# Low pairs made ahead by duos of rows in 32 columns for half tiles 1, 5, 7, and the remainders of weight pieces 8 to 11 taken straight from SBUF

## The chip, the core and the metric

The kernel runs on one core of a Trainium2 chip. The metric is device microseconds (us) of one execution. The compute engines are TensorE (PE, and PEld for its weight loads), VectorE (DVE), ScalarE (ACT) and GpSimd (POOL); SyncE (SP) and ScalarE also start DMA transfers (SPq, ACTq in the trace), and GpSimd starts the gathers. The engines run their own instruction streams in order and meet only at semaphores.

## What is computed

A recommendation model (DLRM) on a batch of 512 rows, all in float32:

```python
dense_out = _mlp(dense, [bw0, bw1, bw2], [bb0, bb1, bb2])          # 13 -> 512 -> 256 -> 128
sparse_embeds = emb_tables[jnp.arange(26)[None, :], sparse]        # 512 x 26 x 128, gathered
features = jnp.concatenate([dense_out[:, None, :], sparse_embeds], axis=1)
inter = jnp.einsum('bnd,bmd->bnm', features, features)             # 27 x 27 per row
interacted = inter[:, _TRIU[0], _TRIU[1]]                          # 351 pairs
concat = jnp.concatenate([dense_out, interacted], axis=-1)         # 479
out = _mlp(concat, [tw0, ..., tw4], ...)                           # 1024, 1024, 512, 256, 1
```

`_mlp` is `relu(x @ W + b)` layer by layer.

## The kernel before

**Tiles.** The batch is cut into 4 tiles of 128 rows (k = 0 to 3), each into two half tiles of 64 rows (s = 0 to 7, tile k has s = 2k and 2k + 1).

**Features.** GpSimd starts 104 gathers in a row (line 412), 13 for each half tile, each of two features for 64 rows, into a ring of 19 buffers `emb`. Stage F(s, j) (line 441) transposes 4, 4, 4 and 1 of them on TensorE into a bank of `psT`; ScalarE (the last one: VectorE) copies the bank into `FT`, which holds 27 features for each of the 64 rows (line 613). Stage D0(s) puts the dense feature into slot 0.

**Pairs.** Stage G(s) makes all pairs of a half tile: one matmul per row, 26 x 26, four rows beside each other in four column groups of the array (line 464). The trace counts two MATMUL records per float32 matmul, so 64 rows are 128 records. The results leave PSUM on two ways. Pairs with a high second feature are copied to their place in `X` (stage EX, line 642, `take_high`, half on VectorE, half on ScalarE). Pairs among the low features are copied to `low` (stage EL, line 627, `take_low`) and from there moved by DMA into other partitions of `X` (`move_rows`, `move_last`, lines 358 and 363; in odd half tiles from 3 on ScalarE starts the last two of the five, stage LM). For half tile 1 alone (`SPLIT`) the pairs are made in two parts: GL (15 x 14) for the low ones, and after more features have come, GH (26 x 12) for the high ones. Stage X(s) waits for the moves and for all EX copies, and splits `X` into `Xhi` and `Xlo` (lines 726, 728).

**Layers.** Every product of the top layers is three fp32r matmuls, hi x hi, hi x lo, lo x hi (stage M, line 493; M(k, layer, n, a, b) is contraction tiles a to b of column half n). Layer 0 takes `D` as contraction tile 0 and `X` as tiles 1 to 3. Stages Z, A and L add the bias, transpose (line 515), and split the activations; M3, MP and Y are the last layers (lines 504, 766, 771). Stage ZD makes the part of layer 0 that comes from `D` for tiles 1 to 3 ahead of time (three matmuls each, line 565).

**Weights.** 17 pieces of 512 KB: SP starts 12 at once and 5 more, together with nothing else ahead of them, once the indices and the bottom layers are done (`bottom_out` 8). ScalarE casts each piece to `whi` (stage C, line 791). The remainder `wlo = raw - whi` is made by VectorE in halves of 512 columns. For pieces 0 to 11 (stage W) TensorE first passes `whi` through PSUM (line 555, two matmuls each), and VectorE subtracts the PSUM bank (line 684); for later pieces (stage R) VectorE reads `whi` in SBUF (line 691). `wide` (biases, 1 MB broadcast) is loaded after the moves of half tile 1.

**Order.** `stages()` is one list written by hand, `ORDER`; each engine's program is that list, filtered. So a stage's place in the list fixes its place in each engine's queue.

## Time and profile before

| | |
|---|---|
| time before, median of 3 runs | 180.11 us (178.56 to 180.53) |
| profiled execution, its own time | 180.88 us |
| its span, first to last instruction | 178.8 us |
| PE busy | 160.0 us, 89% |
| DVE, ACT, POOL busy | 91.3, 74.9, 101.3 us |
| DMA | 18.14 MB, mean 101 GB/s |
| mean granted TensorE clock | 0.962 |

The span is what the trace covers; the execution's own time has 2.1 us more around it. "Idle before" is how long an engine stood still before an instruction, and what released it. The granted clock is 1.0 at 2.4 GHz and 0.5 at 1.2 GHz.

### The profile page before, as it was taken

To read this page: it belongs to the slowest core of one execution; us is meant where nothing else is said; L and a number is where in the kernel's file an instruction comes from. 1 tells how busy PE (TensorE), PEld (TensorE's weight loads), DVE (VectorE), ACT (ScalarE), POOL (GpSimd) and SP (SyncE) were. 2 spreads that over 40 slices of the span, in tenths; PEclk is the share of its full clock that TensorE was granted. 3 is DMA by queue.
4 is the path that set the end of the run, shared out by engine and by line. 5 is a ranking of instruction groups with operands and counts; after the bars stand their busy time and mean duration, and the time that the engine had idled before them with its cause. 6 is when DMAs were issued, how large, how long until landed. Compare 5 with 4: busy or idle time off the path is not lost.

```text
span 178.8 us, 4614 instructions
## 1 busy us (share of the span) xinstructions
PE 160.0 (89%) x1846; PEld 124.3 (70%) x1846; DVE 91.3 (51%) x233; ACT 74.9 (42%) x170; POOL 101.3 (57%) x112
## 2 busy tenths in 40 slices
PE   0899958399699899975999999999999999999994
PEld 0445625167578687764797787889778887888983
DVE  3324786955445779465153634735363564432322
ACT  2666585756423764425032632632263361111100
POOL 4777777777777777777777777777772000000000
PEclk9999999859879999999699999999999999999999
DMA  3999999933821222223222322322231000000000
GB/s 81 318 379 390 389 329 294 339 86 62 291 59 47 44 58 54 55 56 60 50 56 50 64 55 54 63 50 57 50 66 34 4 7 4 0 0 0 4 0 0
DMA packets 9554, 18.14 MB, mean 101 GB/s; under 512 B 3863, under 2 KB 5143, under 8 KB 9406
## 3 DMA queue, kind: packets, MB, share of 16 engines
q1 hardware_dynamic: 5840, 10.98, 17.5%
q0 software_dynamic: 3328, 6.82, 17.0%
q8 instruction: 15, 0.25, 0.6%
q10 hardware_dynamic: 366, 0.05, 0.2%
q14 instruction: 5, 0.04, 0.1%
HBM read 17.60 MB, written 0.00 MB: 98 GB/s over the span
## 4 chain that ended last, share of the span: by engine, by line
PE 73%; POOL 10%; issue 8%; DMA 5%; DVE 3%; DVEq 0%
PE psO L493 47%; POOL emb L412 10%; PE psG L464 7%; PE psT L441 5%; PE psT L515 5%; DMA emb<-in_tables,rows 4%; PE psT L504 3%; PE psT L565 3%; PE psT L555 1%; DVE X L642 1%; DMA sp_idx<-in_sparse 1%; DVE z L748 0%; PE psT L582 0%; DVE low L627 0%; DVE psT L766 0%
## 5 line engine op out<-in xcount | busy, mean ns | idle before, releaser
L412 POOL DMA_INDIRECT emb<-in_tables,rows x104 | 100.1, 963 | 33.0 <-issue 30.2
L493 PE MATMUL psO<-whi,hhi 128*128 128x512 f32 (+1 forms) x104 | 41.7, 401 | 0.0
L493 PE MATMUL psO<-whi,hlo 128*128 128x512 f32 (+1 forms) x104 | 39.0, 375 | 0.0
L493 PE MATMUL psO<-wlo,hhi 128*128 128x512 f32 (+1 forms) x104 | 38.9, 374 | 0.0
L820 ACT ACTIVATE hhi<-psT 128x512 fp32r<-128x512 f32 (+1 forms) x21 | 12.1, 578 | 46.2 <-PE psT L515 46.2
L754 DVE SCALAR_TENSOR_TENSOR hlo<-psT,hhi 128x512 fp32r<-128x512 f32 (+1 forms) x21 | 14.0, 666 | 23.8 <-ACT hhi L820 23.7
L493 PEld LDWEIGHTS psO<-whi,hlo 128*128 128x128 f32 x104 | 19.6, 188 | 3.7
L493 PEld LDWEIGHTS psO<-whi,hhi 128*128 128x128 f32 x104 | 19.6, 189 | 3.3 <-issue 0.3
L493 PEld LDWEIGHTS psO<-wlo,hhi 128*128 128x128 f32 x104 | 19.7, 189 | 2.5
L613 ACT COPY FT<-psT 128x512 f32<-128x512 f32 x24 | 14.6, 626 | 16.0 <-PE psT L441 15.9
L684 DVE TENSOR_TENSOR wlo<-raw,psT 128x512 fp32r<-128x512 f32 x24 | 15.3, 683 | 10.8 <-PE psT L555 10.7
L642 ACT COPY X<-psG 16x32 f32<-16x32 f32 (+4 forms) x80 | 15.6, 219 | 8.9 <-issue 4.9
L464 PE MATMUL psG<-FT 128*26 128x26 f32 (+2 forms) x1152 | 15.2, 190 | 4.6 <-issue 3.4
L464 PEld LDWEIGHTS psG<-FT 128*26 128x26 f32 (+1 forms) x1152 | 12.6, 103 | 9.5 <-issue 7.4
L441 PE MATMUL psT<-ident,emb 128*128 128x128 f32 x104 | 16.6, 279 | 2.7 <-DMA emb<-in_tables,rows 2.7
L791 ACT CAST whi<-raw 128x1024 fp32r<-128x1024 f32 x17 | 17.3, 1045 | 1.4 <-DMA raw<-in_tw 1.4
L642 DVE COPY X<-psG 16x32 f32<-16x32 f32 (+4 forms) x80 | 15.7, 215 | 3.7 <-PE psG L464 2.6
L441 PEld LDWEIGHTS psT<-ident,emb 128*128 128x128 f32 x104 | 12.8, 143 | 6.2 <-issue 2.5
L627 ACT COPY low<-psG 14x224 f32<-14x224 f32 x16 | 8.8, 550 | 18.6 <-PE psG L464 18.5
L748 DVE TENSOR_TENSOR z<-psO,wide 128x512 f32<-128x512 f32 (+1 forms) x13 | 8.5, 651 | 15.1 <-PE psO L493 13.7
L627 DVE COPY low<-psG 14x224 f32<-14x224 f32 x16 | 8.8, 548 | 10.4 <-PE psG L464 10.2
L555 PE MATMUL psT<-whi,ident_r 128*128 128x512 f32 x24 | 11.9, 572 | 2.1 <-ACT whi L791 2.0
(78 smaller groups left out, 178.1 us busy)
## 6 DMA issues: line engine op xcount, KB each, us to landing
raw<-in_tw SPq DMA_DIRECT2D x17, 512.0 KB, 9.9
emb<-in_tables,rows POOLq DMA_INDIRECT x104, 3.0
wide<-in_wide_row SPq DMA_DIRECT2D x1, 1024.0 KB, 4.7
b<-in_bw SPq DMA_DIRECT2D x1, 512.0 KB, 3.5
b<-in_bw SPq DMA_DIRECT2D x1, 128.0 KB, 3.5
X<-low SPq DMA_DIRECT2D x8, 10.5 KB
X<-low SPq DMA_DIRECT2D x8, 8.2 KB
X<-low SPq DMA_DIRECT2D x8, 6.0 KB
```

The lines of the kernel that those rows point to most:

```text
L412: nc.gpsimd.indirect_dma_start(out=emb[:, n % RING, :], out_offset=None, in_=tables, in_offset=bass.IndirectOffsetOnAxis(ap=rows[:, n:n + ...
L441: last = nc.tensor.transpose(ps[:, P * i:P * i + P], emb[:, n % RING, :], ident[:, :])
L464: last = nc.tensor.matmul(psG[m % GBUFS][32 * q:32 * q + rows, NUM_SPARSE * g + js.start:NUM_SPARSE * g + js.stop], features[:, 0:rows], f ...
L493: last = nc.tensor.matmul(ps, a, b, start=(t == first_kt(k, layer) and i == 0), stop=(last_t and i == 2))
L555: nc.tensor.matmul(ps[:, :], ident_r[:, :], whi[layer][:, t, BANK * n:BANK * n + BANK], start=True, stop=True).then_inc(full, 1)
L613: copy(FT[:, :, slot:slot + w], psT[n % TBUFS][:, 0:SUB * w].rearrange("p (f b) -> p b f", f=w)).then_inc(t_put[n % TBUFS], 1)
L627: last = copy(low[:, :, b::4], pairs(m, b)[0:NLOW, 0:NLOW])
L642: last = copy(at, pairs(m, b)[0:r, j + t0:j + t1])
L684: nc.vector.tensor_tensor(wlo[layer][:, t, at], raw[layer][:, t, at], psT[T_JOB[s] % TBUFS][:, :], ALU.subtract).then_inc(w_lo_made, 1)
L754: nc.vector.scalar_tensor_tensor(out=hlo[layer][:, at, :].rearrange("p a b -> p (a b)"), in0=psT[bank][:, 0:P * (at.stop - at.start)], sca ...
L791: nc.scalar.copy(whi[layer][:, t, :], raw[layer][:, t, :]).then_inc(w_hi_made, 1)
L820: nc.scalar.activation(hhi[layer][:, at, :].rearrange("p a b -> p (a b)"), psT[bank][:, 0:P * (at.stop - at.start)], ACT.Relu).then_inc(h_ ...
```

## The change

- **Duos.** Half tiles 1, 5 and 7 (`DUO`) get their low pairs from 32 matmuls of 32 x 28 rather than 64 of 15 x 14: a new buffer `FTL` holds, for row r and row r + 32 side by side, 16 slots each, so one matmul makes both rows' low pairs (and cross products that nobody reads). The F(s, 0) and F(s, 1) banks and the dense feature of these half tiles are copied twice, into `FTL` and into `FT`, `FTL` first. `FTL` lies on the memory of `hhi2` and `hlo2`.
- **All odd half tiles are split** into GL and GH (`SPLIT`), not half tile 1 alone. Even ones stay whole.
- **Moves.** A duo's low pairs lie on 32 partitions, rows 0 to 31 of the half on the first 16, rows 32 to 63 on the others. So each of the four `move_rows` is made twice with half the row length, 8 in all on SP, and `move_last` is 2 transfers per half, 4 in all, by ScalarE (stages LM(s, 0), LM(s, 1)). Other half tiles have 4 + 2 moves, all by SP. `low` alternates between partitions 64 and 0.
- **EX** is 4 copies rather than 5 per group of rows.
- **Remainders.** `VIA_PSUM` is 8: pieces 8 to 11 are stage R, without the 8 matmuls of line 555.
- **X** is split in two parts (tile 0, then tiles 1 and 2 of `X`); TensorE's first X product waits for the first part alone.
- **Weights.** The 5 late pieces start when X(1) is done, `wide` after two of them; layer 2's pieces come ahead of layer 3's.
- **Start.** The row indices of the first 4 gathers are made ahead of the other 100. The identity is made in `ident_raw`, and VectorE copies it to `ident_r` before it touches the dense input; all transposes now use `ident_r`.
- **Order.** The list is rewritten; the ZD stages lie elsewhere: ZD(2, 1), ZD(3, 0) and ZD(3, 1) stood ahead of tile 0's first X product and stand behind it now.

The diff, cut to its core:

```diff
+LOW_AT = [64, 0]
+X_PARTS = 2
+SLOTS = 16
+HALF = SUB // 2
+DUO_GROUPS = HALF // 4
-SPLIT = (1,)
+SPLIT = tuple(range(1, SUBS, 2))
+DUO = (1, 5, 7)
-PIECE_LAYER = [0] * 4 + [1] * 8 + [3] + [2] * 4
+PIECE_LAYER = [0] * 4 + [1] * 8 + [2] * 4 + [3]
-VIA_PSUM = 12
+VIA_PSUM = 8
...
+             ("F", 0, 2), *cast(7), ("F", 0, 3), *w(6), *cast(8), *gram("G", 0), ("EL", 0), ("D0", 1), *w(7), ("DS",), *cast(9),
+             ("F", 1, 0), *w(8), ("EX", 0, 0), ("EX", 0, 1), ("F", 1, 1), *cast(10), *gram("GL", 1), ("EL", 1), *zd(1, 0), *w(9),
+             ("F", 1, 2), ("LM", 1, 0), ("LM", 1, 1), ("M", 0, 0, 0, 0, 1), ("M", 0, 0, 1, 0, 1), ("F", 1, 3), ("X", 0), *gram("GH", 1), ("EX", 1, 0),
+             ("EX", 1, 1), ("X", 1), *zd(2, 0), *zd(1, 1), *w(10), *cast(11)]
...
+            order += g("GL", 1) + e("EL", 1) + lo(1, 0) + before(*e("LM", 1, 0)) + m(1, 1, 6, 8) + z(1, 1) + e("X", 0) + first(("R", 15, 0))
+            order += f(1, 2) + m(2, 0, 0, 2) + turn(1, 1) + before(*e("LM", 1, 1)) + f(1, 3) + lo(1, 1) + first(("R", 15, 1), *cast(16)) + m(2, 0, 2, 3)
+            order += g("GH", 1) + e("EX", 1, 0) + e("EX", 1, 1) + m(2, 0, 3, 8) + ahead(0) + e("X", 1) + z(2, 0) + first(*w(16))
...
+        def move_rows(eng, s, first, a, b):
+
+            at = slice(SUB * (s % 2) + a, SUB * (s % 2) + b)
+            for q, r in enumerate(LOW_ROWS):
+                eng.dma_start(X[32 * q + 32 - r:32 * q + 32, :, at],
+                              low[first:first + r, LOW_J[q] - 1:LOW_J[q] - 1 + SETS_T, a:b]).then_inc(low_moved[s % 2], 16)
...
+                if s in DUO:
+                    for u in range(2):
+                        move_rows(sp, s, SLOTS * u, HALF * u, HALF * (u + 1))
...
-            sp.wait_ge(idx_step, 3)
-            sp.wait_ge(bottom_out, 8)
-            for p in range(EARLY_PIECES, PIECES):
-                load_piece(sp, p)
             sp.wait_ge(ones_made, 1)
             for s in range(SUBS):
                 move_low(s)
                 if s == 1:
-                    sp.dma_start(wide[:, :], wide_row.partition_broadcast(P)).then_inc(wide_loaded, 16)
+
+                    sp.wait_ge(x_split, 2 * X_PARTS)
+                    for p in range(EARLY_PIECES, PIECES):
+                        load_piece(sp, p)
+                        if p == EARLY_PIECES + 1:
+                            sp.dma_start(wide[:, :], wide_row.partition_broadcast(P)).then_inc(wide_loaded, 16)
...
+                if kind == "GL" and s in DUO:
+
+                    w = 2 * (js.stop - js.start)
+                    for g in range(DUO_GROUPS):
+                        for q in range(4):
+                            both = FTL[:, 4 * g + q, :, :]
+                            last = nc.tensor.matmul(
+                                psG[m % GBUFS][32 * q:32 * q + 2 * SLOTS, w * g:w * (g + 1)],
+                                both.rearrange("p u f -> p (u f)"), both[:, :, 1 + js.start:1 + js.stop],
+                                start=True, stop=True)
...
+            if s[1] in DUO and s[2] < F_LOW:
+                wait_duos_free(eng, s[1])
+                first = min(w, SLOTS - slot)
+                copy(FTL[:, :, :, slot:slot + first],
+                     src.rearrange("p (f u r) -> p r u f", f=w, u=2)[:, :, :, 0:first]).then_inc(ftl_put, 1)
...
-                    dve.wait_ge(low_moved, 16 * LOW_MOVES * (n + 1))
+                    wait_moved(dve, n)
...
+                    for i, t in enumerate((slice(0, 1), slice(1, SETS_T))):
+                        nc.vector.tensor_copy(Xhi[:, t, half], X[:, t, half]).then_inc(x_hi_made, 1)
+                        dve.wait_ge(x_hi_made, X_PARTS * n + i + 1)
+                        nc.vector.tensor_tensor(Xlo[:, t, half], X[:, t, half], Xhi[:, t, half].bitcast(F32),
+                                                ALU.subtract).then_inc(x_split, 1)
```

Where it moves instructions, three places. On TensorE, ahead of tile 0's first X product, before the change (G(0) is the 26x26 row, GL(1) the 15x14 row, line 441 are transposes of gathered rows, line 555 the passes of pieces 8 to 11):

```order
L464 MATMUL psG<-FT 26x26 x64
L441 MATMUL psT<-ident,emb 128x128 x4
L555 MATMUL psT<-whi,ident_r 128x512 x2
L441 MATMUL psT<-ident,emb 128x128 x4
L555 MATMUL psT<-whi,ident_r 128x512 x2
L464 MATMUL psG<-FT 15x14 x64
L555 MATMUL psT<-whi,ident_r 128x512 x2
```

and with it (line 470 are the transposes, 595 the passes, 506 and 496 the pairs):

```order
L506 MATMUL psG<-FT 26x26 x64
L595 MATMUL psT<-whi,ident_r 128x512 x2
L470 MATMUL psT<-ident_r,emb 128x128 x8
L496 MATMUL psG<-FTL 32x28 x32
L605 MATMUL psT<-whi,Dhi 128x512
```

Three pairs of passes have gone from behind G(0), one has moved behind it, and the low pairs of half tile 1 are 32 matmuls. On VectorE, from the low copies of half tile 0 to those of half tile 1, with the change (692 and 689 are EL, 777 and 778 the dense feature, 749 stage W, 760 and 762 the split of `D`, 756 stage R, 705 stage EX, twice four copies):

```order
L692 COPY low<-psG 14x224 x2
L777 COPY FTL<-D 128x64
L778 COPY FT<-D 128x64
L749 TENSOR_TENSOR wlo<-raw,psT 128x512 x2
L760 CAST Dhi<-D 128x512
L762 TENSOR_TENSOR Dlo<-D,Dhi 128x512
L756 TENSOR_TENSOR wlo<-raw,whi 128x512 x2
L705 COPY X<-psG 17x3x16
L705 COPY X<-psG 20x3x16
...
L689 COPY low<-psG 32x224 x2
```

The split of `D` (760, 762) and the dense feature with its second copy (777, 778) stand between the two EL stages now. On SP, from the last early piece to the first late one, before:

```order
L354 DMA raw<-in_tw 128x1024 x12
L354 DMA raw<-in_tw 128x4x256
L354 DMA raw<-in_tw 128x2x512 x4
L358 DMA X<-low 14x3x64
L358 DMA X<-low 11x3x64
```

and with the change, the moves of half tile 1 and what follows:

```order
L382 DMA X<-low 14x3x32
L382 DMA X<-low 11x3x32
L382 DMA X<-low 8x3x32
L382 DMA X<-low 5x3x32
...
L376 DMA raw<-in_tw 128x2x512 x2
L420 DMA wide<-in_wide_row 128x2048
L376 DMA raw<-in_tw 128x2x512 x2
L376 DMA raw<-in_tw 128x4x256
```

The late pieces have moved from ahead of all moves to behind those of half tiles 0 and 1, and a duo's four moves stand there twice.

## Rows read from the trace of the kernel before

**Rows 1.** Stretches: length; PE, PEld, DVE, ACT, POOL busy; clock; DMA share; GB/s.

```profile
24.30:34.95 10.65, 5.75 (x146) 3.55 (x145) 8.68 (x24) 8.03 (x18) 8.20 (x9) 0.96 0.99 319
34.95:51.86 16.91, 14.85 (x291) 11.08 (x292) 9.20 (x26) 8.82 (x20) 12.65 (x15) 0.72 0.48 134
51.86:85.15 33.29, 29.57 (x394) 23.79 (x392) 21.29 (x54) 15.49 (x38) 25.67 (x26) 1.00 0.26 54
85.15:88.87 3.72, 3.72 (x10) 2.88 (x11) 0.10 (x1) 0.00 (x0) 2.81 (x4) 0.54 0.24 54
...
118.65:148.50 29.85, 29.68 (x397) 24.41 (x396) 15.62 (x46) 12.18 (x35) 12.59 (x14) 1.00 0.17 35
```

**Rows 2.** Timeline of PE up to tile 0's first X product: start, us, what.

```profile
28.64 1.84 PE L464 MATMUL psG<-FT 128*26 128x26 f32 x128 [0.31 <-DVE FT L613]
34.95 0.86 PE L441 MATMUL psT<-ident,emb 128*128 128x128 f32 x2 [0.64 <-DMA emb<-in_tables,rows]
36.60 1.82 PE L464 MATMUL psG<-FT 128*15 128x14 f32 x128
46.49 0.29 PE L464 MATMUL psG<-FT 128*26 128x12 f32 x16 [1.75 <-issue]
51.86 0.40 PE L493 MATMUL psO<-whi,Xhi 128*128 128x512 f32 x1
```

**Rows 3.** Timeline, POOL: gathers 20 and 103 of 0 to 103; landing of all gathers.

```profile
29.18 0.94 POOL L412 DMA_INDIRECT emb<-in_tables,rows  x1 [0.31 <-issue]
134.26 0.95 POOL L412 DMA_INDIRECT emb<-in_tables,rows  x1 [0.30 <-issue]
DMA to landing us min/median/max: 2.6/3.0/7.2
```

**Rows 4.** Timeline, the wait ahead of tile 1's first X product.

```profile
77.80 0.50 PE L464 MATMUL psG<-FT 128*26 128x26 f32 x36 [1.15 <-issue]
82.13 2.03 ACT L642 COPY X<-psG 16x32 f32<-16x32 f32 x10 [2.65 <-issue]
85.15 0.63 PE L493 MATMUL psO<-whi,Xhi 128*128 128x512 f32 x1 [2.06 <-issue]
```

**Rows 5.** The chain that ended last, in order of time: start, us, what.

```profile
42.27 0.71 PE psT L565 x3
62.04 0.51 issue
109.19 0.69 PE psO L493 x3
109.88 0.71 PE psG L464 x54
```

**Rows 6.** Groups by line and by form: busy, mean ns of one, idle before.

```profile
L555 PE MATMUL psT<-whi,ident_r 128*128 128x512 f32 x24 | 11.9, 572 | 2.1 <-ACT whi L791 2.0
L642 DVE COPY X<-psG 16x32 f32<-16x32 f32 (+4 forms) x80 | 15.7, 215 | 3.7 <-PE psG L464 2.6
L613 ACT COPY FT<-psT 128x512 f32<-128x512 f32 x24 | 14.6, 626 | 16.0 <-PE psT L441 15.9
L627 DVE COPY low<-psG 14x224 f32<-14x224 f32 x16 | 8.8, 548 | 10.4 <-PE psG L464 10.2
L691 DVE TENSOR_TENSOR wlo<-raw,whi 128x512 fp32r<-128x512 f32 x10 | 6.4, 685 | 0.0
L709 DVE COPY FT<-D 128x64 f32<-128x64 f32 x8 | 1.9, 242 | 0.8 <-ACT D L781 0.7
L697 DVE TENSOR_TENSOR Dlo<-D,Dhi 128x512 fp32r<-128x512 f32 x1 | 0.7, 691 | 0.0
```

**Rows 7.** Timeline, moves of half tiles 1 (39.99) and 5 (113.17), and X(5).

```profile
39.99 3.31 SPq L358 DMA_DIRECT2D X<-low  x4
113.17 2.51 SPq L358 DMA_DIRECT2D X<-low  x3
117.47 0.29 DVE L726 CAST Xhi<-X 128x192 fp32r<-128x192 f32 x1 [1.04 <-DMA X<-low]
```

More of the change, by code:

```diff
@@ L84, in gram @@
     def gram(kind, s):
-        return [(kind, s, c) for c in range(2)]
+        return [(kind, s)]
     def zd(k, n):
@@ L124, in before, with first, ahead @@
             return list(stages) if k > 0 else []
+        def first(*stages):
+            return list(stages) if k == 0 else []
+        def ahead(j):
+            return [("F", 2 * k + 4, j)] if k + 2 < TILES else []
         more = k + 1 < TILES
-        order += m(0, 0, 1, 4) + (f(0, 1) if k == 1 else []) + z(0, 0) + before(("A", k - 1, 2, 0), ("L", k - 1, 2, 0)) + m(0, 1, 1, 3)
+        order += m(0, 0, 1, 4) + z(0, 0) + first(*w(11)) + before(("A", k - 1, 2, 0), ("L", k - 1, 2, 0)) + m(0, 1, 1, 3)
@@ L298, in dlrm @@
         g_taken_act = sem("g_taken_act")
-        low_moved = sem("low_moved")
+        low_moved = [sem(f"low_moved{n}") for n in range(2)]
+        last_moved = sem("last_moved")
         x_hi_made = sem("x_hi_made")
@@ L459, in gram @@
-                rows, js = {"G": (NUM_SPARSE, slice(0, NUM_SPARSE)), "GL": (HIGH, slice(0, NLOW)),
-                            "GH": (NUM_SPARSE, slice(NLOW, NUM_SPARSE))}[kind]
-                for g in range(GCHUNK * c, GCHUNK * (c + 1)):
-                    for q in range(4):
-                        features = FT[:, 4 * g + q, :]
-                        last = nc.tensor.matmul(
-                            psG[m % GBUFS][32 * q:32 * q + rows, NUM_SPARSE * g + js.start:NUM_SPARSE * g + js.stop],
-                            features[:, 0:rows], features[:, 1 + js.start:1 + js.stop], start=True, stop=True)
+                kind, s = stage
@@ new lines, in gram @@
+                js = PART[kind]
+                if kind == "GL" and s in DUO:
+                    w = 2 * (js.stop - js.start)
[6 more added lines that the diff above has]
+                                start=True, stop=True)
+                else:
+                    w = js.stop - js.start
+                    n = HIGH if kind == "GL" else NUM_SPARSE
+                    for g in range(GROUPS):
+                        for q in range(4):
+                            features = FT[:, 4 * g + q, :]
+                            last = nc.tensor.matmul(
+                                psG[m % GBUFS][32 * q:32 * q + n, w * g:w * (g + 1)],
+                                features[:, 0:n], features[:, 1 + js.start:1 + js.stop], start=True, stop=True)
@@ new lines, in put_features, with pairs, wait_moved @@
+            copy(FT[:, :, slot:slot + w], src.rearrange("p (f b) -> p b f", f=w)).then_inc(t_put[n % TBUFS], 1)
+        def pairs(kind, s, b, j0, j1):
+            m = G_JOB[kind, s]
+            js = PART[kind]
+            width = js.stop - js.start
+            bank = psG[m % GBUFS][32 * b:32 * b + 32, 0:GROUPS * width]
+            return bank.rearrange("p (g j) -> p j g", j=width)[:, j0 - js.start:j1 - js.start]
+        def wait_moved(eng, s):
+            by_sp, by_act = low_moves(s)
+            eng.wait_ge(low_moved[s % 2], 16 * by_sp)
+            if s % 2:
+                eng.wait_ge(last_moved, 16 * by_act)
```

210 lines of the change are left out of this document (99 added, 111 removed).

## Prediction

> **What bounds the kernel now.** I read the stretches first [rows 1]. TensorE is busy 29.57 of 33.29 us in tile 0's stretch (51.86 to 85.15) and 29.68 of 29.85 in a later one, at a granted clock of 1.00; from 51.86 on the time is TensorE's own work plus a few waits. Ahead of 51.86 it isn't: between 24.30 and 34.95 TensorE is busy 5.75 of 10.65 us while the DMA share is 0.99, and from there to 51.86 the clock is 0.72 in the mean.
>
> Next, what ends that first part [rows 2]. TensorE waits until 34.95 for the gathers of half tile 1. Gather 20, the last that GL(1) needs, starts at 29.18 and lands some 6 us later, where the median of all gathers is 3.0 and the slowest 7.2 [rows 3]: the 5 late weight pieces (2.6 MB, of 3.4 MB moved at 319 GB/s in this stretch) go through the same DMA engines. GL(1) starts at 36.60, and the first X product, the start of the dense part, at 51.86.
>
> Third, the one long wait inside the dense part [rows 4]: TensorE stands 2.06 us before 85.15, for X(3). ScalarE's EX copies start at 82.13 only, since ScalarE was issuing two moves (2.65 idle, "issue"). After the wait the clock is 0.54 for 3.72 us [rows 1]: 9 products take 3.72 us and would take 2.08 at the 0.69 for three [rows 5], so 1.6 are lost. G(3) also has a pause of 1.15 [rows 4] and the chain one of 0.51 at 62.04 [rows 5], where G(2) follows right on the last feature copy.
>
> Last, the gathers. They run back to back, one per 1.25 us, and the last starts at 134.26 [rows 3]; whatever TensorE gains, tile 3's rows can't come sooner.
>
> **Start, to the first X product: 51.86 becomes 45.3, a gain of 6.6.** The late pieces now wait for X(1), so the DMA engines are free when gather 20 is out: it lands after 3.0, and the gathers start some 0.4 earlier, since three operations on 4 columns precede them and not on 104. 29.18 - 0.4 + 3.0 = 31.8 against 34.95. Two ScalarE copies of 0.63 [rows 6] later GL(1) can run, at 33.1. That is not what decides, though. G(0) ended at 30.48 [rows 2]. Two pairs of passes (four of 0.5 us, [rows 6]) no longer stand ahead of it, and a wait for a cast among them: I take 27.8. Then VectorE has, ahead of EL(1): EL(0) 1.1, two dense copies 0.5, W(7) 1.4, the split of `D` 1.1, R(8) 1.4, eight EX copies 1.7 [rows 6], with gaps 7.3; it comes to EL(1) at 35.1 and ends it at 36.2. The eight moves cost SP 0.83 each, as four took 3.31, and they land 1.8 after the last was issued (113.17 + 2.51 to 117.47) [rows 7]: 36.2 + 6.6 + 1.8 = 44.6. The first part of X(1) is split 0.3 later, with semaphores some 0.4, and TensorE starts at 45.0 to 45.6. GH(1) isn't late: its last gather, 25, lands about 38, GH ends by 40.6, EX by 42.4. If the duo's copies or moves are slower than their rows of before, this start is late by the same amount. Bounds: 43.0 (GH, EX and split alone) to 49.0 (the gathers still land after 7).
>
> SP now waits for X(1) ahead of the late pieces; behind them stand `wide`, which Z of layer 1 first needs, and the moves of half tile 2. Issue takes under 4 us and 3.6 MB land by about 56; the first of their users comes later than that (the casts some 9 us after the start, bias and moves 15 or more), so this wait costs nothing of itself.
>
> R for W on pieces 8 to 11 removes eight passes, 4 us of TensorE, but it stands mostly idle there, so their worth is in the order above and nothing beside it. VectorE's subtraction costs the same from SBUF (0.685) as from PSUM. The extra index operations and the identity copy put the bottom layers back by some 0.7 us; that is hidden under weight loads, up to where `D` is needed for G(0).
>
> **Tile 0's stretch: 33.29 becomes 35.6.** Three ZD stages have moved in, 0.71 each [rows 5]: +2.1. G(3) is GL(3) and GH(3) now. A whole G takes 1.84 for 128 records, and the narrow 15 x 14 one took 1.82 [rows 2], so width costs nothing and records do: 14 ns each. Two parts are 3.7, G(3) was 1.8 + 0.5 at full clock with its pause: +1.2 (0 to +1.9). G(2) has another product between it and the last feature copy: -0.5. The wait for X(3) goes: GL(3) ends about 10 us ahead of the first X product of tile 1 (seven tiles of layer 2's first half, two of layer 1, GH, three small stages), EL and SP's six moves need 1.3 + 4.8 + 1.8 = 7.9, and ScalarE issues none: -2.1. But TensorE stands idle from 42 to 45 now, and a stop of 1.75 or 2.06 us was followed by half clock both times, one of 0.51 or 1.15 not [rows 2, 4, 5]; so I charge the 1.6 lost us to this stretch. Sum 2.1 + 1.2 - 0.5 - 2.1 + 1.6 = +2.3. Tile 1 starts its X products at 45.3 + 35.6 = 80.9 and not at 85.15, and without the 1.6 behind it.
>
> **Tiles 1 and 2: +2.7.** A duo has 64 records, 0.9 us at 14 ns; below nothing it can't be, and if columns decide it is that of a whole GL, 1.8. I take 0.95 twice, 1.9. Its moves are the new wait: from the end of GL, EL 1.3, eight moves 6.6, landing 1.8, split 0.4 make 10.1, and TensorE has 10.2 of work there in tile 1, 9.8 in tile 2 (one feature stage less). I take 0.4 each, 0.8; 0 if the moves are a little quicker. Twice the copies of features on ScalarE, 1.3 per duo, lie under products.
>
> The page TensorEngine Tiling of the Trainium skill, under Tiling Modes, says that changing between tile shapes drains TensorE. Here the G row follows the product row without a gap (109.19 + 0.69 = 109.88, [rows 5]). With three more parts there are six more switches; at the overlap of two products, an estimate of 0.16 each, the page's rule would add 1.0 and give 178 for the sum below.
>
> **Sum.** -6.6 + 2.3 - 1.6 + 2.7 = -3.2. The span goes from 178.8 to 175.6, the profiled execution's 180.9 to 177.7; that execution lies 0.8 above the median of 180.11, so against the median I predict **176.9 us**.
>
> **Rivals.**
> - *The gathers become the floor.* F(7, 2) needs gather 102, which starts at 134.26 - 1.25 - 0.4 = 132.6 and lands at 135.6. TensorE would be there at about 137. Behind it are 8.3 us to tile 3's products and the 30.3 from 148.50 to the end: no end before 174.2, so 175.5 against the median. For it: any two of my charges (clock, duo wait, GL) may fall away. Against it: each is seen in a row. It needs 1.4 us less TensorE time than I sum. The page DMA: Bandwidth & Descriptors (SWDGE vs HWDGE vs iDMA) says that a sequencer's time to start a DMA is usually small beside the DMA; by it the moves would be quick and this case would come. The rows of 0.83 to issue and 1.8 to land say otherwise here.
> - *The start gains half.* If landing isn't ruled by the late pieces, or VectorE's queue ends EL(1) 3 us later (its DMA-late casts push W(7) and R(8)), tile 0 starts at 48.5: 180.1, no change. For it: VectorE is busy 8.68 of 10.65 us there [rows 1].
> - *Slower: the duo's moves stop TensorE and its clock.* SP's eight moves gate each of tiles 2 and 3. If a stop grows to 1.7 us, the half clock follows as above, and a tile pays 2.0 + 1.6. That needs 1.05 per move, or EL on 32 partitions and rows of 128 B slower by 1.6 in all. Both tiles: 7.2 - 0.8 on top, 183.3. Against it: three rows of other shapes (0.83, 0.84) agree.
>
> **Chances.** The forecast 0.46 (its own range 175.8 to 178.4), the gather floor 0.16, half the start 0.22, the stopping moves 0.12, anything else 0.04. The range must reach over the floor's 175.5 and the half start's 180.1: 174.8 to 181.0. About 1% is what a measurement of this kernel can tell from no change. Faster by over 1% (below 178.3) is the first two and a small rest less the forecast's upper edge: 0.61. Within 1%: 0.23. Slower: 0.16.
>
> **What would show it.** Right: gather 20's transposes at about 32, the first X product of tile 0 at 45 with the clock at half behind it, eight moves in 6.6 us, no stop and full clock at tile 1's first X product near 81, tile 3's at 145. Wrong: GL(1)'s copies later than 36, moves of over 1 us, a half clock before tiles 2 or 3, or waits for gathers in F(3, .) or F(2, 1), where the late pieces now run beside them.

## The result, and the profile after

The change makes the kernel slower: 188.3 us median of 4 runs (186.61 to 190.24) against 180.32 (178.56 to 180.85) for the kernel before on the same chip, a ratio of 1.043 with a 95% interval of 1.029 to 1.057. The prediction was 176.9 us, faster. The profiled execution took 190.24 us, its span is 188.2, its mean granted clock 0.946 (before: 178.8 and 0.962). The profiled execution is the slowest of the four, 1.9 us above their median, so the miss taken apart below is 12.6 us where the median's is 11.4.

Lines of the page of the changed kernel: busy time, the granted clock and the DMA share in 40 slices of 4.7 us, one of the DMA queues, the chain's shares, and the two groups of the pair matmuls:

```profile
PE 165.3 (88%) x2030; PEld 128.2 (68%) x2030; DVE 94.0 (50%) x239; ACT 78.2 (42%) x160; POOL 101.9 (54%) x112
...
PEclk9999999585799969999999999879999999999999
DMA  3999972223599522232223222322110000000000
...
q8 instruction: 16, 0.26, 0.6%
...
PE 72%; issue 9%; POOL 8%; DMA 6%; DVE 4%; DVEq 0%
...
L506 PE MATMUL psG<-FT 128*26 128x12 f32 (+2 forms) x1152 | 17.7, 187 | 8.3 <-issue 6.5
L506 PEld LDWEIGHTS psG<-FT 128*26 128x26 f32 (+1 forms) x1152 | 14.3, 104 | 14.0 <-issue 12.4
```

The clock falls at three places (slices 8 to 11, 15, and 26 and 27). The pair matmuls (L506, L464 of before) number 1152 records as before, besides the 192 of the duos, but have 6.5 us of idle ahead of them with no releaser ("issue"), where before it was 3.4.

| first X product of tile | 0 | 1 | 2 | 3 | end of span |
|---|---|---|---|---|---|
| before | 51.86 | 85.15 | 118.41 | 148.50 | 178.8 |
| predicted | 45.3 | 80.9 | 113.9 | 145.3 | 175.6 |
| after | 48.22 | 89.39 | 126.25 | 158.01 | 188.2 |

So the start gained 3.6 of 6.6 us, tile 0's stretch is 41.2 and not 35.6, tile 1's 36.9 and not 33.0, and the rest is as predicted. The misses are 2.9, 5.6, 3.9 and 0.4, less 0.1 in the tail, together 12.6 before rounding.

The timeline of the changed kernel at these places (start, us, engine, what, idle before):

```profile
31.84 0.33 PE L470 MATMUL psT<-ident_r,emb 128*128 128x128 f32 x1 [0.98 <-DMA emb<-in_tables,rows]
33.48 1.39 PE L496 MATMUL psG<-FTL 128*32 128x28 f32 x64 [1.32 <-issue]
35.19 1.11 DVE L689 COPY low<-psG 32x224 f32<-32x224 f32 x2 [0.67 <-PE psG L496]
36.38 6.71 SPq L382 DMA_DIRECT2D X<-low  x8
38.09 3.04 ACTq L389 DMA_DIRECT2D X<-low  x4
40.55 0.57 PE L506 MATMUL psG<-FT 128*26 128x12 f32 x49 [0.48 <-DVE FT L664]
41.72 0.24 PE L506 MATMUL psG<-FT 128*26 128x12 f32 x3 [0.59 <-issue]
42.38 0.24 PE L506 MATMUL psG<-FT 128*26 128x12 f32 x4 [0.42 <-issue]
42.99 0.66 PE L506 MATMUL psG<-FT 128*26 128x12 f32 x11 [0.37 <-issue]
43.80 1.24 PE L506 MATMUL psG<-FT 128*26 128x12 f32 x61 [0.16 <-issue]
45.52 2.00 DVE L705 COPY X<-psG 17x48 f32<-17x48 f32 x8 [4.04 <-PE psG L506]
48.22 0.80 PE L535 MATMUL psO<-whi,Xhi 128*128 128x512 f32 x1 [0.33 <-DVE Xlo L798]
...
66.28 0.35 PE L506 MATMUL psG<-FT 128*26 128x26 f32 x20 [3.81 <-issue]
...
112.98 6.68 SPq L382 DMA_DIRECT2D X<-low  x8
113.00 1.20 ACTq L389 DMA_DIRECT2D X<-low  x2
115.87 1.29 ACTq L389 DMA_DIRECT2D X<-low  x2
116.52 0.87 PE L506 MATMUL psG<-FT 128*26 128x12 f32 x55
117.78 1.37 PE L506 MATMUL psG<-FT 128*26 128x12 f32 x30 [0.39 <-issue]
119.57 1.26 PE L506 MATMUL psG<-FT 128*26 128x12 f32 x43 [0.42 <-issue]
...
152.25 2.29 PE L506 MATMUL psG<-FT 128*26 128x12 f32 x128
```

Up to the moves of half tile 1 the times came as worked out: transposes at 31.84, EL(1) ending at 36.3, eight moves in 6.71 us. One of them is partly luck. EL(1) was to wait for VectorE's queue, but VectorE was free at 34.5 and stood 0.67 us for GL(1), which ran at half clock (0.50 from 32.8 to 39.2) and took 1.4 us, not 0.9. Then two things appear for which no term stood:

- **GH in pieces.** GH(1) runs from 40.55 to 44.97, 4.4 us, and GH(5) from 116.52 to 120.76, 4.2, each cut into batches with pauses of 0.16 to 0.59 between them. In the kernel before a block of 128 records took 1.8 where nothing stopped it; its GH(1), with a pause of 1.75 in it [rows 2], took 3.8. GH(7) at 152.25, the same code as GH(1), takes 2.2.
- **One long pause.** G(2) stands still for 3.81 us, 20 records before its end.

Behind the pause of G(2) and behind GH(5) comes half clock; at GH(1) it begins inside the block, at 42.70. Stretches of the changed kernel (length; PE, PEld, DVE, ACT, POOL busy; clock; DMA share; GB/s):

```profile
42.70:49.40 6.70, 5.80 (x81) 4.18 (x82) 3.47 (x14) 3.42 (x10) 5.18 (x6) 0.50 0.33 61
61.18:66.62 5.44, 1.59 (x129) 1.35 (x129) 2.14 (x4) 0.13 (x1) 4.22 (x5) 0.99 0.48 130
66.62:69.90 3.28, 3.28 (x9) 2.60 (x9) 0.00 (x0) 0.39 (x1) 2.56 (x3) 0.50 0.32 65
120.83:124.40 3.57, 3.57 (x10) 2.82 (x10) 2.73 (x12) 1.89 (x8) 2.77 (x3) 0.54 0.24 55
```

At 66.62 and at 120.83 TensorE is busy throughout, at 1.2 GHz: half of 3.28 us and some 1.6 of 3.57 (clock 0.54) are lost.

### The profile page after: what moved, and what is told of

Its sections match the earlier page's. It is cut to its first block, busy times and chain, and to the rows that moved or that the text cites. A ratio compares the mean times of both kernels' runs of the same rounds, so it can differ in the third digit from the quotient of the medians.

```text
span 188.2 us, 5014 instructions
## 1 busy us (share of the span) xinstructions
PE 165.3 (88%) x2030; PEld 128.2 (68%) x2030; DVE 94.0 (50%) x239; ACT 78.2 (42%) x160; POOL 101.9 (54%) x112
## 4 chain that ended last, share of the span: by engine, by line
PE 72%; issue 9%; POOL 8%; DMA 6%; DVE 4%; DVEq 0%
PE psO L535 46%; PE psG L506 9%; POOL emb L441 8%; DMA emb<-in_tables,rows 5%; PE psT L470 5%; PE psT L557 5%; PE psT L546 3%; DVE X L705 2%; PE psT L605 2%; DMA sp_idx<-in_sparse 1%; PE psG L496 1%; PE psT L595 1%; DVE z L818 0%; PE psT L622 0%; DVE low L692 0%
## 5 line engine op out<-in xcount | busy, mean ns | idle before, releaser
L506 PE MATMUL psG<-FT 128*26 128x12 f32 (+2 forms) x1152 | 17.7, 187 | 8.3 <-issue 6.5
L506 PEld LDWEIGHTS psG<-FT 128*26 128x26 f32 (+1 forms) x1152 | 14.3, 104 | 14.0 <-issue 12.4
L705 ACT COPY X<-psG 17x48 f32<-17x48 f32 (+1 forms) x64 | 15.1, 237 | 16.8 <-PE psG L506 16.0
L470 PE MATMUL psT<-ident_r,emb 128*128 128x128 f32 x104 | 18.2, 282 | 3.6 <-DMA emb<-in_tables,rows 3.5
L705 DVE COPY X<-psG 17x48 f32<-17x48 f32 (+1 forms) x64 | 15.1, 235 | 12.3 <-PE psG L506 11.3
L470 PEld LDWEIGHTS psT<-ident_r,emb 128*128 128x128 f32 x104 | 13.4, 142 | 9.2 <-DMA emb<-in_tables,rows 3.5
L749 DVE TENSOR_TENSOR wlo<-raw,psT 128x512 fp32r<-128x512 f32 x16 | 10.2, 683 | 9.0 <-PE psT L595 9.0
L557 PE MATMUL psT<-ident_r,z 128*128 128x128 f32 x80 | 12.3, 274 | 0.2 <-DVE z L818 0.2
L557 PEld LDWEIGHTS psT<-ident_r,z 128*128 128x128 f32 x80 | 9.7, 140 | 3.3 <-DVE z L818 1.0
L756 DVE TENSOR_TENSOR wlo<-raw,whi 128x512 fp32r<-128x512 f32 x18 | 11.6, 684 | 0.0
```

The lines of the kernel that those rows point to most:

```text
L470: last = nc.tensor.transpose(ps[:, P * i:P * i + P], emb[:, n % RING, :], ident[:, :])
L506: last = nc.tensor.matmul(psG[m % GBUFS][32 * q:32 * q + n, w * g:w * (g + 1)], features[:, 0:n], features[:, 1 + js.start:1 + js.stop], s ...
L557: last = nc.tensor.transpose(ps[:, P * i:P * i + P], src[:, P * i:P * i + P], ident[:, :])
L705: last = copy(at, pairs(kind, s, b, j, j + SETS_T)[0:r])
L749: nc.vector.tensor_tensor(wlo[layer][:, t, at], raw[layer][:, t, at], psT[T_JOB[s] % TBUFS][:, :], ALU.subtract).then_inc(w_lo_made, 1)
L756: nc.vector.tensor_tensor(wlo[layer][:, t, at], raw[layer][:, t, at], whi[layer][:, t, at].bitcast(F32), ALU.subtract).then_inc(w_lo_made, 1)
```

## Experiments, first set: what cuts GH into pieces

Theory M: the moves of a duo, which are in flight beside GH, disturb TensorE's supply, so GH(1) and GH(5) are long. Theory L: the late weight pieces and `wide`, which now load beside tile 0's stretch, are the cause of what goes wrong there. Theory P: the pauses hang on the place in TensorE's program.

**a1_late_early**: the changed kernel with the late pieces at their old place.

```diff
+            sp.wait_ge(idx_step, 6)
+            sp.wait_ge(bottom_out, 8)
+            for p in range(EARLY_PIECES, PIECES):
+                load_piece(sp, p)
...
-                    sp.wait_ge(x_split, 2 * X_PARTS)
-                    for p in range(EARLY_PIECES, PIECES):
-                        load_piece(sp, p)
-                        if p == EARLY_PIECES + 1:
-                            sp.dma_start(wide[:, :], wide_row.partition_broadcast(P)).then_inc(wide_loaded, 16)
+                    sp.dma_start(wide[:, :], wide_row.partition_broadcast(P)).then_inc(wide_loaded, 16)
```

> The changed kernel with the five late weight pieces started once the bottom layers are done, and wide behind the moves of half tile 1, as before the change. Supply theory (TensorE's pauses inside the pair matmuls are waits for its own instructions, which come by DMA and queue behind weight pieces): the 3.8 us pause inside G(2) goes or falls under 1.5 us, the transposes of half tile 1 wait to about 35 us again, span about 185. Rival (the pause in G(2) has nothing to do with the late pieces): the pause of some 3.8 us stays, span 189 or more.

One execution: 187.15 us, X products at 51.22, 86.68, 123.1 and 154.87. The start is 3.0 later, so the late pieces' new place is worth 3 us to the start, as far as single executions show; G(2) has no pause (1.73), and tile 0's stretch is 35.5, as the prediction had it. GH(1) took 4.3, GH(5) 4.1 and GH(7) 2.2 as in the changed kernel.

**a2_no_duo**: no duos, so six moves for each half tile, all by SP.

```diff
-DUO = (1, 5, 7)
+DUO = ()
```

> The changed kernel without duos: half tiles 1, 5 and 7 make their low pairs in 64 matmuls and have 4 + 2 moves from SP. Moves theory (the eight moves of a duo, in flight during GH, chop GH(1) and GH(5) into small batches with 0.4 us gaps): GH(1) and GH(5) take 1.8 to 2.2 us and not 4.4, no half clock behind GH(5), span 182 to 184. Supply theory: 64 more records per half tile shift the stream, the pauses move elsewhere but the sum of issue pauses in pair matmuls stays 8 to 12 us, span 187 to 190.

One execution: 186.28 us. GH(5) took 2.24; GH(1) took 3.04, less than 4.4 but not the 1.8 to 2.2 that were expected; the first X product came at 45.45. But G(4) paused 1.78 and GL(3) took 3.85, places that were quiet before, and TensorE stood 3.1 us for a gather beside the late pieces:

```profile
54.27 0.47 PE L470 MATMUL psT<-ident_r,emb 128*128 128x128 f32 x1 [3.09 <-DMA emb<-in_tables,rows]
```

So tile 0's stretch was 41.1. Something of the duos lengthens GH(5), and their moves go with them here; something else puts single long pauses here and there.

**a3_pad32**: the changed kernel with 32 matmuls of 16 x 16 added at TensorE's start, where it is idle. That is 128 more records ahead of all others.

```diff
                     pe.wait_ge(ident_r_made, 1)
+                    for i in range(32):
+                        nc.tensor.matmul(psT[TBUFS - 1][32 * (i % 4):32 * (i % 4) + 16, 0:16], ident[:, 0:16], ident[:, 0:16],
+                                         start=True, stop=True)
                     pe.wait_ge(dense_step, 3)
```

> The changed kernel with 32 tiny extra matmuls (128 instructions of TensorE) at its start, written to a bank that nothing reads. Supply theory: the places where a block of instructions ends shift by 128, so the pauses in the pair matmuls lie at other records or in other blocks (GH(1), GH(5) or G(2) may lose theirs, another gets one). Moves theory and a theory of PSUM or SBUF conflicts: same blocks, same lengths as in the changed kernel, only 1 us at the start differs.

One execution: 190.19 us. G(2) lost its pause; GH(3) got one of 2.47, 28 records before its end, and there was one of 1.68 right behind GL(3) and one of 1.48 in G(4). GH(1) and GH(5) stayed in pieces (5.3 and 4.4). This speaks for P for the single pauses and against it for GH(1) and GH(5).

**a4_no_moves5**, **c1_no_sp5**, **c2_no_act5**: the changed kernel without all moves of half tile 5, without SP's eight, without ScalarE's four.

```diff
-    return sum(8 if n in DUO else 6 for n in subs), sum(4 if n in DUO else 0 for n in subs)
+    return sum(0 if n == 5 else 8 if n in DUO else 6 for n in subs), sum(4 if n in DUO and n != 5 else 0 for n in subs)
...
-                if s in DUO:
+                if s == 5:
+                    pass
+                elif s in DUO:
...
-                    move_last(act, s[1], SLOTS * u, HALF * u, HALF * (u + 1), last_moved)
+                    if s[1] != 5:
+                        move_last(act, s[1], SLOTS * u, HALF * u, HALF * (u + 1), last_moved)
```

(c1 has the SP part alone, c2 the ScalarE part alone.)

> The changed kernel without the moves of half tile 5 (its low pairs don't reach X). Moves theory: GH(5) takes 1.8 to 2 us and not 4.3, the clock stays full behind it, span 5 us shorter than the changed kernel's 188. Supply theory: GH(5) is chopped as before (4 us), span as the changed kernel's within 1 us.

> The changed kernel without SP's eight moves of half tile 5 (ScalarE's four stay; part of its low pairs don't reach X). a4_no_moves5 took GH(5) from 4.24 us to 1.71. If it is the eight moves: GH(5) 1.7 to 2 us here too, span 181 to 183. If it is the four one-partition transfers of ScalarE, two of them issued right ahead of GH(5): GH(5) stays at 4 us and more, span 186 or more.

> The changed kernel without ScalarE's four transfers of half tile 5, SP's eight stay. If it is the eight moves: GH(5) stays at 4 us and the clock is at half behind it. If it is ScalarE's transfers, or only both together: GH(5) 1.7 to 2.3 us.

GH(5) in the timelines of a4, c1 and c2, in this order:

```profile
112.99 1.78 PE L508 MATMUL psG<-FT 128*26 128x12 f32 x128
```

```profile
109.47 0.89 PE L508 MATMUL psG<-FT 128*26 128x12 f32 x87
110.65 0.86 PE L508 MATMUL psG<-FT 128*26 128x12 f32 x41 [0.29 <-issue]
```

```profile
113.28 1.27 PE L506 MATMUL psG<-FT 128*26 128x12 f32 x78
114.76 0.39 PE L506 MATMUL psG<-FT 128*26 128x12 f32 x23 [0.20 <-issue]
115.56 0.75 PE L506 MATMUL psG<-FT 128*26 128x12 f32 x27 [0.41 <-issue]
```

No move: 1.7 us to the next product. ScalarE's four alone: 2.0. SP's eight alone: 3.0. Both: 4.1 to 4.4 in four kernels (after, a1, a3, and p3 below). So neither kind of move does it alone, and the 3.0 of c2 is what neither theory expected. In a4 full clock followed and tile 1's stretch was 32.4, not 36.9: this one cause is worth 4.5 us. GH(1), whose moves stayed in all three, took 4.4 and 4.9 in a4 and c1, in pieces, but in c2 3.1 in one piece, with the same moves and gathers beside it; what differed there isn't known:

```profile
41.02 3.12 PE L506 MATMUL psG<-FT 128*26 128x12 f32 x128 [0.48 <-DVE FT L664]
```

The executions took 183.5, 179.83 and 185.01 us.

**e2_no_gathers**: the changed kernel with all its moves, without the 26 gathers of half tiles 6 and 7, which run beside tile 1.

```diff
-            for n in range(SUBS * PAIRS):
+            for n in range(6 * PAIRS):
...
-                    pe.wait_ge(gathered[n % RING], 16 * (n // RING + 1))
+                    if n < 6 * PAIRS:
+                        pe.wait_ge(gathered[n % RING], 16 * (n // RING + 1))
```

> The changed kernel without the gathers of half tiles 6 and 7 (26 of 104, those that are issued from about the start of tile 1's products on); TensorE does not wait for them, so the rows of these two half tiles are stale. All eight and four moves of half tile 5 stay. GH(5) took 1.7 us with no moves beside it, 2.0 with ScalarE's four, 3.0 with SP's eight and 4.1 to 4.4 with both. Theory one (the moves break up GH(5) only together with gathers that run beside them): GH(5) falls to about 2.2 us, which GH(7) takes with all its moves and no gathers; tile 1's stretch is then 33 to 34 us, not 36.9, and the span about 184 to 185. Theory two (the moves alone do it, and GH(7) escapes for another reason, such as its place in the program): GH(5) stays at 4.1 to 4.4 us and the stretch at 36 to 37. GH(1) should stay long, above 4 us, by both, since the gathers of half tiles 2 and 3 still run beside it. The late weight pieces are as in the changed kernel, and so is the pause in G(2).

One execution: 180.55 us. The same moves, and GH(5) in one piece:

```profile
106.90 6.68 SPq L382 DMA_DIRECT2D X<-low  x8
110.45 2.24 PE L507 MATMUL psG<-FT 128*26 128x12 f32 x128
```

Tile 1's stretch was 32.6. GH(1), with gathers beside it, was still in pieces (4.85). So GH(5) takes its length from the moves and the gathers together, and this fits GH(7), which has all its moves beside it (148.76 to 155.48) but comes when the gathers are over, and escapes. (G(2) had no pause in this execution, which the expectation had not foreseen; the third set says why that can be.)

## Experiments, second set: parts of the change on the kernel before, and hybrids

**c3_before_r8**: the kernel before with the remainders of pieces 8 to 11 from SBUF, nothing else.

```diff
-VIA_PSUM = 12
+VIA_PSUM = 8
```

> The kernel before the change with the remainders of pieces 8 to 11 straight from SBUF, and nothing else. As predicted (TensorE idles there anyway, worth only in the order): within 1% of before, at most 1 us faster. Rival (the passes are on the path from 35 to 40 us, where the clock is at half): 1.5 to 2.5 us faster.

180.89 us (180.13 to 182.13) against 178.72, ratio 1.014 (1.006 to 1.021): slower, where "at most 1 us faster" or more was expected. The work removed buys nothing. In its trace the first X product came 1.5 us sooner (50.33 for 51.86), and G(3)'s pause grew from 1.15 to 2.08, and it moved by 12 records, from x36 to x24 before the end ([rows 4] has the x36):

```profile
50.33 0.39 PE L493 MATMUL psO<-whi,Xhi 128*128 128x512 f32 x1
77.56 0.36 PE L464 MATMUL psG<-FT 128*26 128x26 f32 x24 [2.08 <-issue]
```

This profiled execution took 180.32 us and that of the kernel before 180.88, so the two traces don't show where the 1.4% between the medians go.

**c4_before_late**: the kernel before with the late pieces behind X(1), and the casts of pieces 12 and 13 behind it.

```diff
+                    sp.wait_ge(x_split, 2)
+                    for p in range(EARLY_PIECES, PIECES):
+                        load_piece(sp, p)
```

> The kernel before the change with the five late weight pieces behind X(1) and wide after two of them, casts 12 and 13 behind X(1). If the late pieces cost inside tile 0 what they do in the changed kernel (waits for gathers or for instructions of 3 to 5 us between 50 and 85): first X product of tile 0 at 48 to 50 rather than 51.9, tile 1's no sooner than 85, time the same or 1 to 3 us slower. If they cost nothing there, as I had predicted: 2 to 3 us faster.

182.24 us (181.46 to 183.5), ratio 1.018 (1.012 to 1.024). The first X product came 2.0 earlier, at 49.82, but ScalarE then stood in those casts with tile 0's activations queued behind them:

```profile
53.28 1.05 ACT L791 CAST whi<-raw 128x1024 fp32r<-128x1024 f32 x1 [4.28 <-DMA raw<-in_tw]
57.01 1.04 ACT L791 CAST whi<-raw 128x1024 fp32r<-128x1024 f32 x1 [2.68 <-DMA raw<-in_tw]
```

TensorE waited 3.96 us. That loss is of my place for the casts, so the run says nothing of the late pieces in the changed kernel, where the casts come later.

**b5b_ex_share**: the kernel before, with three of the four EX groups of half tile 3 on VectorE, since X(3) was waited for [rows 4].

```diff
+                    if s[1:] == (3, 0):
+                        dve.wait_ge(low_taken_act, 4)
+                    take_high(nc.vector.tensor_copy, dve, s[1], (0, 2) if s[1:] == (3, 0) else (s[2],), g_taken_dve)
...
+                    if s[1:] != (3, 0):
+                        take_high(nc.scalar.copy, act, s[1], (2 + s[2],), g_taken_act, 2 if s[1] == 3 else 1)
```

> The kernel before the change, but for half tile 3 VectorE makes three of the four groups of high copies and ScalarE, which issues two moves there, one. If ScalarE's late copies alone make TensorE wait before tile 1's first X product: X(3) is ready about 0.5 us sooner, the stop falls from 2.06 to 1.5, perhaps without the half clock behind it: 0.5 to 2 us faster. If the moves landing are as late: no change.

178.66 us, ratio 0.999 (0.996 to 1.003), no change. The wait went from 2.06 to 1.77 only.

**h1_hybrid** and **h2_hybrid_early**: the changed kernel through tile 0, with a duo for half tile 1 alone and the order of before from tile 1 on; h2 also has the late pieces at their old place.

```diff
-SPLIT = tuple(range(1, SUBS, 2))
+SPLIT = (1, 3)
-DUO = (1, 5, 7)
+DUO = (1,)
+SHARED = (5, 7)
```

> The changed kernel up to the end of tile 0's stretch (duo for half tile 1, half tile 3 split), and the order of before for tiles 1 to 3: half tiles 5 and 7 whole, no moves in flight while pairs are made there, SP 4 moves and ScalarE 2. If moves beside the pair matmuls are what tiles 1 and 2 lost: tile 1's stretch 31.7 to 33 us and not 36.9, tile 2's 29.9 to 30.5, time 176 to 184, by how tile 0's stretch (35 to 41) falls out. If the loss there comes from elsewhere (copies into FTL, the six small halves of X): 185 and more.

> The same with the five late weight pieces and wide where the kernel before has them. Late pieces inside tile 0 cost some 5 us there against 3 at the start: first X product at 51, tile 0's stretch 35.5, time 179 to 181 and a narrow spread. If the place of the late pieces makes no difference: the same time as h1_hybrid within 1%.

h1: 183.85 us (181.59 to 186.23). h2: 186.58 (183.52 to 188.29), ratio 1.030 (1.022 to 1.037). Neither beats the kernel before. With half tile 5 whole again, and four and two moves, tile 1's stretch was 32.4 in h1 and 32.0 in h2, as h1's expectation had it if the duo's moves are what tile 1 lost. Tile 2's in h1 was 32.7, not the 29.9 to 30.5 expected, and h2 was expected at 179 to 181. Both still had GH(1) in pieces (4.2 and 4.5) and a pause of 1.7 in G(7), which was quiet. And h2 had G(2)'s pause with no late piece in flight, at the changed kernel's record:

```profile
63.57 1.32 PE L516 MATMUL psG<-FT 128*26 128x26 f32 x108
67.28 0.35 PE L516 MATMUL psG<-FT 128*26 128x26 f32 x20 [2.38 <-issue]
```

That ends theory L as the only cause of this pause. The clock behind it was full (same columns as the stretches above):

```profile
67.30:71.00 3.70, 3.70 (x35) 3.06 (x35) 1.03 (x2) 1.70 (x4) 2.83 (x3) 1.00 0.28 57
```

## Experiments, third set: the single pauses

The page counts a queue that carries TensorE's own program: q8, 15 packets before, 16 after. The trace keeps each of them: 16384 bytes, about 1 us long. I numbered all records of TensorE's queue (matmuls, weight loads and the queue's own), the first being 0, and put the packets beside the pauses (a pause counts here from the end of the queue's last record, weight loads too, so GH(1)'s 1.75 of [rows 2] is 1.53):

```
kernel, block       record of restart  pause us  restart at  packet from .. to   restart after packet
before  GH(1)         961 = 193+256*3    1.53      46.50     44.25 .. 45.21        1.29
before  G(3)         1729 = 193+256*6    1.15      77.81     75.30 .. 76.34        1.47
after   G(2)         1217 = 193+256*4    3.81      66.27     63.76 .. 64.86        1.41
a3      GL(3)        1729 = 193+256*6    1.67      73.89     71.48 .. 72.57        1.32
a3      GH(3)        1985 = 193+256*7    2.47      82.55     80.27 .. 81.21        1.34
a3      G(4)         2497 = 193+256*9    1.48     104.52    102.15 .. 103.29       1.23
c3      G(3)         1729 = 193+256*6    2.08      77.57     74.89 .. 76.04        1.53
h1      G(7)         3521 = 193+256*13   1.69     141.57    139.16 .. 140.14       1.43
h2      G(2)         1217 = 193+256*4    2.38      67.30     64.97 .. 65.93        1.37
```

These are nine of the 21 border pauses of over 1 us; "block" is the block of pairs that the pause cuts or directly follows. Every one of the 21 stands at record 193 + 256 n and ends 1.2 to 1.5 us after such a packet. The page Runtime: NRT & Kernel Launch of the Trainium skill (Instruction fetch mechanics) says that an engine's instruction memory is refilled in 16 KiB blocks of 256 instructions; the packets and positions agree. It also says that crossing a block's border is mostly hidden; the rows above do not agree where the 256 instructions ahead of the border are small and dense.

The counting in reverse is the test. By the times of the profiles I took two shifts of the kernel before, one with the borders as far apart in time as they go and the worst one, and a small shift of the changed kernel. All use the edit of a3 with another count (27, 12 and 4 matmuls: 108, 48 and 16 records).

> The kernel before, with 27 matmuls of 16 x 16 added at its very start, where TensorE is idle: 108 more records of TensorE ahead of everything else, and nothing else changed. Theory one (TensorE's instructions arrive in packets of 256; a pause comes where TensorE reaches the border of a packet less than about 4 to 7 us after the border before): with this shift the borders lie in other places, and by the times of the profile before the shortest distances are 2.6 to 3.2 us near 107 and 5.4 to 6.2 elsewhere. The pauses of 1.75 us in GH(1) (16 records from its end) and of 1.15 in G(3) (36 from its end) go, one of about 1 us may come near 107 to 110, and the time falls by 0.5 to 2.5 us. All remaining pauses stand at record 193 + 256 n, as before the shift. Theory two (the pauses belong to the matmuls or to the traffic beside them): GH(1) keeps its pause at x16 and G(3) at x36, and the time doesn't change.

> The same with 12 such matmuls, 48 records: the worst shift by the same reckoning. Theory one: the borders stand only 1.5 us apart near 138, 2.7 near 61 and 2.8 near 27, so TensorE pauses about 2.4 us in G(6) near 140 and about 1.3 in G(2) near 64, and half clock can follow; the time rises by 2 to 5 us. Theory two: no change within 0.5%.

> The changed kernel with 4 such matmuls at its start, 16 records. Theory one: the two borders around G(2) stand 6.2 us apart and not 5.0, so its pause of 3.8 us (1.0 in another run, none in three) shrinks below 1 or goes, at record 36 from the block's end and not 20 if it stays; GH(1) and GH(5) stay broken up into 3 to 5 pieces and above 4 us, since that is of the moves and gathers; the time is 184 to 188 us. Theory two: G(2) pauses at x20 for 1 to 3.8 us as in the changed kernel.

| | time | ratio to before | pauses over 1 us in pair blocks: block, record, us, restart after packet |
|---|---|---|---|
| p1 | 182.14 (180.07 to 184.37) | 1.013 (1.009 to 1.018) | G(2) 1473, 2.80, 1.46; G(7) 3521, 1.95, 1.23 |
| p2 | 183.26 (182.31 to 185.72) | 1.020 (1.013 to 1.028) | G(0) 449, 4.24, 1.37; GL(1) 705, 1.53, 1.53 |
| p3 | 185.83 (184.28 to 190.32) | 1.033 (1.026 to 1.040) | G(2) 1217, 2.51, 1.50 |

(The block near 140 that p2's expectation calls G(6) is G(7).) Timeline of p1, G(2) and G(7), of p2, G(0), and of p3, G(2):

```profile
59.74 1.32 PE L464 MATMUL psG<-FT 128*26 128x26 f32 x106 [0.47 <-issue]
63.86 0.35 PE L464 MATMUL psG<-FT 128*26 128x26 f32 x22 [2.80 <-issue]
...
144.23 0.40 PE L464 MATMUL psG<-FT 128*26 128x26 f32 x27 [1.95 <-issue]
```

```profile
27.97 1.87 PE L464 MATMUL psG<-FT 128*26 128x26 f32 x125 [0.31 <-DVE FT L616]
34.08 0.29 PE L464 MATMUL psG<-FT 128*26 128x26 f32 x3 [4.24 <-issue]
```

```profile
66.02 0.57 PE L506 MATMUL psG<-FT 128*26 128x26 f32 x27 [2.51 <-issue]
```

The rule for the places held: every pause of over 1 us is at 193 + 256 n again, though the code had moved under it, and GH(1) and G(3) of the kernel before lost theirs in p1 (2.09 and 1.93 us whole). In which blocks the pauses would come, and how long, was forecast wrongly. p1 was to have about 1 us near 107 to 110, and paused 2.80 in G(2) and 1.95 in G(7). p2 was to have 2.4 in G(7) and 1.3 in G(2), and had less than 1 at both borders (0.82 right behind G(7) and 0.31) but 4.24 in G(0) and 1.53 in GL(1). p3 kept 2.51 in G(2), not under 1, and 27 records from its end, not 36. Idle-time instructions at the very start, which do nothing, cost 1 to 2%; the pauses at the moved borders are what the traces show for it. Over all 17 traces there are 29 border pauses of 0.3 to 4.2 us, and all restart 1.23 to 1.53 us after their packet.

I expected p1 to be faster by 0.5 to 2.5 us, and it is slower: the distance between borders is half of the matter, the packet's own delay the other. But for ten that come up to 0.8 sooner, each of 250 packets starts after TensorE passes a border, on the median 1.4 us later (181 within 2), but 28 of them 4 to 6.5 us later. Of the 21 pauses of over 1 us, 16 had a late packet (3.8 to 6.4 us: 5.9 in p1's G(2), 6.3 in the changed kernel's). The other five had an early one (1.1 to 2.2), but there TensorE went from one border to the next in 2.0 to 2.6 us. For the changed kernel's G(2) the DMA view of the stretch (57.4 to 63.7; packets, MB, share of 16 engines) shows queues full of late weights and `wide`:

```profile
q1 hardware_dynamic: 968, 1.43, 64.7%
q0 software_dynamic: 240, 0.48, 24.9%
```

But in p1 and h2 nothing but gathers ran there and the packets were 5.9 and 5.3 late. What holds such a packet back stays open. The delay also differs from execution to execution at the same place: in G(2) the pause was 1.0 us in c2 with the packet 3.4 late, and there was none in a1, c1, a4 and e2 with the packet at most 2.1 late.

## Why the prediction was wrong, point by point

- **The start (45.3, came at 48.22).** Right were gather 20's landing and the eight moves (6.71 for 6.6). The step that failed is "GH(1) isn't late: its last gather, 25, lands about 38, GH ends by 40.6, EX by 42.4". GH(1) began at 40.55, 1.8 later than that, behind the last feature bank and products at half clock; alone, this would have stayed hidden behind the moves. But GH(1) itself took 4.4 us and not 1.8, so EX ran to 47.52 and X waited for EX, not for the moves (their last issue ended at 43.09). Of the 2.9 us missed I put 2.6 down to the pieces of GH(1), an estimate from these rows. The price of 14 ns a record was taken from blocks that nothing stopped, though GH(1) of before had taken 3.8 with its pause [rows 2]; the change puts GH beside more moves, and the gathers.
- **Tile 0's stretch (35.6, came 41.2).** This is the largest part of the miss. The pause of 3.81 in G(2) and the half clock behind it (3.28 us long, half lost) make 5.5. No term stood for it. The rows had it twice, though: a pause of 1.75 in GH(1) [rows 2] and of 1.15 in G(3) [rows 4], both "issue". I took G(3)'s as an accident that the split might cure (+1.2 with a range of 0 to 1.9), and did not ask what was common to both. a1, with no pause there, measured 35.5: the other terms (ZD moved in, two parts for G(3), no wait for X(3)) held as a sum, though not each: GH(3) with 2.17 was 0.4 longer than a block of before, and by the prediction's own figures G(3)'s two parts are +1.4 (3.7 less 1.8 + 0.5), not +1.2. The charge for half clock at the start was 1.6; the clock was back at 49.4, so it was about 0.6. The rule behind the charge, half clock behind a stop of about 1.7 us or more, came from two rows of one trace and doesn't hold in others: full clock followed stops of 2.38 (h2, G(2)) and 2.42 us (c4, at 89.74).
- **Half clock at tile 1's start goes.** X(3) was not waited for and the clock at 89.39 was full: right.
- **Tile 1's stretch (33.0, came 36.9).** The duo (0.90 for 0.95) and the moves ahead of X(5) were right: TensorE did not stop for them. The step that failed is GH(5), priced like any block: it took 4.2 for 1.8, and 1.6 us more went in the half clock behind it. a4 and e2 take this away and get 32.4 and 32.6.
- **Tile 2's stretch (31.4, came 31.8) and the tail (30.3, came 30.2).** Right: here no gather runs beside the moves.
- **The mode switch.** Nothing of the 1.0 us showed: GL(7), with products on both sides, took 0.69 us up to the next product.
- **The rivals.** What came was dearer than any of them (183.3) and lay in the 0.04 for anything else. The gathers were never the floor. The start of 48.22 is nearly the 48.5 of the rival "the start gains half", but neither of its reasons came: gather 20 landed in time, and EL(1) ended at 36.3. The slower rival named the duo's moves, but by another way: it had TensorE stop for their landing, at over 1.05 us a move. They took 0.84. They cost time before they land, while GH runs. By what way is not settled. The borders explain the single pauses, but GH's batches (49, 3, 4, 11, 61 records in GH(1)) do not begin at borders: the one border in GH(1), record 705, lies inside its fourth batch, the one in GH(5), 2753, inside its second, and the packets for them had landed 7.3 and 4.5 us before TensorE got there. So late packets of the program are not what cuts GH. The experiments show the condition (moves and gathers at once) and its price, not the mechanism.
- **Remainders from SBUF.** Priced at nothing beside the order. Alone on the kernel before (c3) they cost 1.4%. With 24 records fewer ahead of it the border stands 12 matmul records later in G(3), 5.3 us behind the border before and not 6.9, and its pause grew by 0.9. That the moved borders make up the whole 1.4% is not shown.

So of the 12.6 us missed, 5.0 are GH(1) and GH(5) in pieces (2.6 + 2.4), 3.8 the border pause, and 3.2 the half clock that followed G(2) and GH(5) (1.6 + 1.6); the rest is small terms of both signs. No version tried beats the kernel before; the nearest complete one is b5b_ex_share, equal to it.

## What to carry to other kernels

Count a dense block of small matmuls in instructions as well as in time: 128 records with their weight loads are 256 instructions, the size of one packet of TensorE's program, used up in 1.8 us, while a packet needs 1.4 to start, 1.0 to move and 1.4 more to be usable, and often longer. In these traces every pause of over 1 us marked "issue" inside such a block was at such a border; any edit that adds or removes TensorE instructions anywhere ahead shifts all borders behind it, so compare two kernels block by block before crediting or blaming the edit. Keep chains of small SBUF-to-SBUF moves out of the time of such a block where gathers run too. Behind a stop of 1.7 us or more give half clock a chance and not a fixed charge: some of these stops had it behind them and some had not.
